# A graph-attention kernel: its prologue put in another order and divided differently among the engines

## The diff under test

In the prologue the order of several things is changed. GpSimd does the powers of the four layernorm chunks with two loads between each and the next, in place of one power, six loads, three powers. The receiving scores come from matmuls of one column, eight per chunk (`rank`), into their own PSUM columns, and their maximum is taken from there; H is made by `project` with the bias b added by a one-row matmul, in the order 0, 1, 2, and for chunk 3 after the first two attention tiles. The chunks are transposed in the order 0, 2, 1, 3. DVE keeps H of chunks 0 and 1, ACT of 2 and 3. G of chunk 0 stays with GpSimd; for the other three chunks ACT makes the product and its upper part (16 activations a chunk, `split_G`) and GpSimd the lower part (`finish_G`) after `count_edges` of steps 5, 9 and 13. ACT copies the first row vector into PSUM in two halves, where DVE copied it in one. Clock-keeping matmuls: 150 ahead of the attention become 70, and 14 and 8 are new further up.

```diff
--- before.py
+++ after.py
@@ -143,6 +143,8 @@
         H32 = flat(adj8[:, NT - T - 25:NT - T - 8, :]).bitcast(F32)[:, 0:T * A].rearrange("p (t a) -> p t a", a=A)
+        ranks = dis
+
         def c_full(q):
             return stage[:, q % (C - 1), :]
@@ -192,6 +194,7 @@
         BUFFERS = 3
         EARLY = 4
+        FINISH = (6, 10, 14)
         def weights(n):
@@ -219,6 +222,9 @@
         h0T_ready = sem("h0T_ready")
         H_psum = sem("H_psum")
         H_kept = sem("H_kept")
+        H_kept_act = sem("H_kept_act")
+        r_psum = sem("r_psum")
+        G_split = sem("G_split")
         s_psum = sem("s_psum")
         rmax_part = sem("rmax_part")
         rmax_row = sem("rmax_row")
@@ -285,7 +291,9 @@
-        H_BANK = (4, 4, 0, 4)
+        H_AREA = (0, 1, 2, 2)
+        TURNS = (0, 2, 1, 3)
+        R_COL = 420
         G_PARTS = [(0, 2), (2, R)] + [(q * R, (q + 1) * R) for q in range(1, C)]
@@ -342,14 +350,21 @@
                                at[c, t:t + 2].rearrange("t p i -> p t i")).then_inc(adj_loaded[m % LOADS], 16)
             chunk_cols = [slice(q * R, (q + 1) * R) for q in range(C)]
-            power(POW_LN0[0], rstd, 0, chunk_cols[0])
-            pool.wait_ge(x_loaded[C - 1], 16)
-            for m in range(LOADS):
-                load(m)
-            for q in range(1, C):
+            for q in range(C):
                 power(POW_LN0[q], rstd, 0, chunk_cols[q])
-
-            def make_G(part, t0, t1):
+                if q >= 1:
+                    load(2 * q - 2)
+                    load(2 * q - 1)
+
+            def finish_G(part):
+
+                t0, t1 = G_PARTS[part]
+                pool.wait_ge(G_split, part - 1)
+                nc.gpsimd.tensor_tensor(gbuf[:, t0:t1, A:A + D], H32[:, t0:t1, 0:D], gbuf[:, t0:t1, 0:D],
+                                        ALU.subtract).then_inc(g_ready, 1)
+
+            def make_G(part):
+                t0, t1 = G_PARTS[part]
                 product, high = H32[:, t0:t1, 0:D], gbuf[:, t0:t1, 0:D]
                 nc.gpsimd.tensor_tensor(product, product, gj[:, t0:t1].unsqueeze(2).broadcast_to([P, t1 - t0, D]),
                                         ALU.mult).then_inc(g_step, 1)
@@ -379,9 +394,11 @@
                         load(m + LOADS)
                     if m == EARLY:
                         pool.wait_ge(g_scaled, 1)
-                        pool.wait_ge(H_kept, C)
-                        for part, (t0, t1) in enumerate(G_PARTS):
-                            make_G(part, t0, t1)
+                        pool.wait_ge(H_kept, 1)
+                        make_G(0)
+                        make_G(1)
+                    if m in FINISH:
+                        finish_G(2 + FINISH.index(m))
                     if k >= 1:
                         count_edges(c, k)
                     if c >= 1 and k == 3:
@@ -417,21 +434,36 @@
                 ins.then_inc(h0_ready[q], 1)
             def keep_h0T(q):
-                act.wait_ge(h0T_psum, q + 1)
-                nc.scalar.activation(h0T[:, q * CW:(q + 1) * CW], area(q % 2), ACT.Copy).then_inc(h0T_ready, 1)
+                k = TURNS.index(q)
+                act.wait_ge(h0T_psum, k + 1)
+                nc.scalar.activation(h0T[:, q * CW:(q + 1) * CW], area(k % 2), ACT.Copy).then_inc(h0T_ready, 1)
             norm0(0)
             keep_h0T(0)
             norm0(1)
-            for q in range(1, C):
+            for q in TURNS[1:]:
                 keep_h0T(q)
-            act.wait_ge(shift_ready, 1)
+
+            def keep_H_act(q):
+                act.wait_ge(H_psum, q + 1)
+                nc.scalar.activation(H32[:, q * R:(q + 1) * R, 0:D],
+                                     area(H_AREA[q]).rearrange("p (t d) -> p t d", d=D), ACT.Copy).then_inc(H_kept_act, 1)
+
+            def split_G(part):
+
+                t0, t1 = G_PARTS[part]
+                for t in range(t0, t1):
+                    ins = nc.scalar.activation(gbuf[:, t, 0:D], H32[:, t, 0:D], ACT.Copy, scale=gj[:, t:t + 1])
+                for t in range(t0, t1):
+                    ins = nc.scalar.activation(H32[:, t, 0:D], H32[:, t, 0:D], ACT.Copy, scale=gj[:, t:t + 1])
+                ins.then_inc(G_split, 1)
+
             def c_exp(q):
                 act.wait_ge(s_psum, q + 1)
                 if q == C - 1:
-                    act.wait_ge(c_ready, 1)
+                    act.wait_ge(c_ready, 2)
                 nc.scalar.activation(c_full(q), area(2), ACT.Relu, bias=col(C_PBS),
                                      scale=1 - SLOPE).then_inc(c_step, 1)
                 act.wait_ge(c_step, 3 * q - 2)
@@ -441,18 +473,20 @@
                                      scale=P_SCALE * BELOW).then_inc(c_step, 1)
             def place_c(q):
-                act.wait_ge(c_ready, q + 1)
+                act.wait_ge(c_ready, q + 2)
                 wait(act, p_ready, q * T)
                 nc.scalar.activation(cbp, cb[:, q * CW:(q + 1) * CW], ACT.Copy).then_inc(c_placed, 1)
             halves_of = [slice(f * HW, (f + 1) * HW) for f in range(2)]
             act.wait_ge(s_psum, 1)
+            act.wait_ge(shift_ready, 1)
             for w in halves_of:
-                nc.scalar.activation(c_full(0)[:, w], area(0)[:, w], ACT.Relu, bias=col(C_PBS),
+                nc.scalar.activation(c_full(0)[:, w], area(2)[:, w], ACT.Relu, bias=col(C_PBS),
                                      scale=1 - SLOPE).then_inc(first_c, 1)
-            nc.scalar.activation(vj[:, :], H32[:, :, D], ACT.Exp, bias=col(C_M8R),
+            act.wait_ge(shift_ready, 2)
+            nc.scalar.activation(vj[:, :], ranks[:, :], ACT.Exp, bias=col(C_M8R),
                                  scale=1 - SLOPE).then_inc(vg_ready, 1)
-            nc.scalar.activation(gj[:, :], H32[:, :, D], ACT.Exp, bias=col(C_M2R), scale=SLOPE).then_inc(vg_ready, 1)
+            nc.scalar.activation(gj[:, :], ranks[:, :], ACT.Exp, bias=col(C_M2R), scale=SLOPE).then_inc(vg_ready, 1)
             for f, w in enumerate(halves_of):
                 act.wait_ge(first_c, f + 1)
                 nc.scalar.activation(c_full(0)[:, w], c_full(0)[:, w], ACT.Exp, scale=-1.0).then_inc(first_c, 1)
@@ -460,9 +494,20 @@
                 act.wait_ge(first_c, f + 3)
                 nc.scalar.activation(halves(cb[:, w])[:, 1, :], c_full(0)[:, w], ACT.Copy,
                                      scale=P_SCALE * BELOW).then_inc(first_c, 1)
+            for f, w in enumerate(halves_of):
+                act.wait_ge(c_ready, f + 1)
+                nc.scalar.activation(cbp[:, w], cb[:, w], ACT.Copy).then_inc(c_placed, 1)
             nc.scalar.activation(col(C_E0), col(C_NB), ACT.Exp).then_inc(scal_ready, 1)
+            keep_H_act(2)
+            act.wait_ge(g_scaled, 1)
+            act.wait_ge(H_kept, 2)
+            split_G(2)
+            keep_H_act(3)
             for q in range(1, C):
                 c_exp(q)
+                if q < C - 1:
+                    act.wait_ge(H_kept_act, q)
+                    split_G(q + 2)
             def norm1(c, rows=range(R)):
@@ -496,7 +541,7 @@
                 norm1(c)
                 act.wait_ge(h1_ready, c + 1)
                 if c == 0:
-                    act.wait_ge(c_ready, C)
+                    act.wait_ge(c_ready, C + 1)
                 dis_h(c)
             act.wait_ge(acc_free, C - 1)
             for q in range(C - 1):
@@ -598,52 +643,70 @@
             def turn_h0(q):
                 pe.wait_ge(h0_ready[q], 1)
-                if q >= 2:
-                    pe.wait_ge(h0T_ready, q - 1)
+                k = TURNS.index(q)
+                wait(pe, h0T_ready, k - 1)
                 for t in range(R):
-                    mm = pe.transpose(area(q % 2)[:, t * P:(t + 1) * P], h0[:, q * R + t, :], ident[:, :])
+                    mm = pe.transpose(area(k % 2)[:, t * P:(t + 1) * P], h0[:, q * R + t, :], ident[:, :])
                 mm.then_inc(h0T_psum, 1)
             def project(q):
-                pe.wait_ge(h0T_ready, q + 1)
                 if q == 0:
-                    pe.wait_ge(wprod_kept, 4)
+                    pe.wait_ge(h0T_ready, 3)
+                if q == 1:
+                    pe.wait_ge(h0T_ready, C)
                 if q == 2:
-                    pe.wait_ge(h0T_ready, C)
-                elif q >= 1:
-                    pe.wait_ge(H_kept, (q + 1) // 2)
-                for t in range(R):
-                    mm = pe.matmul(acc(H_BANK[q], t, A), h0T[:, (q * R + t) * P:(q * R + t + 1) * P], wtr,
+                    pe.wait_ge(first_c, 2)
+                if q == 3:
+                    pe.wait_ge(H_kept_act, 1)
+                for f in range(2):
+                    for t in range(f * RH, (f + 1) * RH):
+                        pe.matmul(area(H_AREA[q])[:, t * D:(t + 1) * D],
+                                  h0T[:, (q * R + t) * P:(q * R + t + 1) * P], wtr[:, 0:D],
+                                  start=t == f * RH, stop=False, skip_group_check=True)
```

(90 more changed lines are left out.)

## The program it belongs to

```python
h = maximum(layernorm(x), 0)
# layer 0, graph attention
H = h @ W.T + b
s = H @ a_s                 # sender score, one per row
r = H @ a_r                 # receiver score, one per column
e = leaky_relu(A * s + A * r.T, 0.2)
att = softmax(where(A > 0, e, -9e15), axis=1)
x = x + att @ H
# layer 1
h = maximum(layernorm(x), 0)
deg = clip(adj.sum(axis=1), 1)
dis = deg ** -0.5
diffusion = (dis[:, None] * adj * dis[None, :]) @ h - h
sim = h @ h.T / (norms[:, None] * norms[None, :])
attn = softmax(beta * sim * adj, axis=1)
out = x + diffusion + sigmoid(alpha) * (attn @ h - h)
```

## The kernel as it stood

| | before |
|---|---|
| time, median of three | 718.27 us |
| the profiled execution: time, span | 717.62 us, 715.4 us |
| busy, PE / DVE / ACT / POOL | 682.6 / 595.6 / 364.4 / 169.8 us |
| first attention matmul | 48.92 us |
| score matmuls of chunk 1, begin | 51.84 us |
| end of the attention (L719 begins) | 249.12 us |
| busy of PE in 49 to 60, 60 to 70, 70 to 80, 80 to 90 us | 11.00, 10.00, 10.00, 10.00 us |
| busy of PE in 90 to 100, 110 to 120, 120 to 130 us | 8.74, 7.96, 8.01 us |
| granted TensorE clock in 10 to 20, 20 to 30, 30 to 40 us | 1.00, 0.62, 0.87 |

### One profiled run, no edit

The page is one execution under the profiler, slowest core; times in us unless marked ns, Lnnn a source line. Parts: engine busy times, 40 slices in busy tenths (PEclk is TensorE's granted clock), DMA queues, the critical chain, the costliest instruction groups (busy, mean ns, idle before and its releaser), DMA issues.

```text
span 715.4 us, 20269 instructions
## 1 busy us (share of the span) xinstructions
PE 682.6 (95%) x8415; PEld 569.1 (80%) x8415; DVE 595.6 (83%) x829; ACT 364.4 (51%) x477; POOL 169.8 (24%) x164
## 2 busy tenths in 40 slices
PE   6699997998999999999999999999999999999995
PEld 5589997997988988888877777777777777777774
DVE  4778899899999965253268889999999999999997
ACT  3321301102005152111058888888888888888883
POOL 4659936928748150000000000000000000000000
PEclk9799999999999999999999999999999999999999
DMA  7931996997989002100000000001000000000000
GB/s 157 106 38 14 101 107 49 101 91 57 105 78 86 3 2 45 30 17 16 16 2 1 0 0 0 2 1 29 0 0 2 1 29 0 1 1 1 29 0 29
DMA packets 34784, 24.10 MB, mean 34 GB/s; under 512 B 9904, under 2 KB 34608, under 8 KB 34736
## 3 DMA queue, kind: packets, MB, share of 16 engines
q0 software_dynamic: 17408, 16.78, 26.4%
q1 hardware_dynamic: 17328, 6.62, 3.7%
HBM read 69.54 MB, written 2.10 MB: 100 GB/s over the span
## 4 chain that ended last, share of the span: by engine, by line
PE 69%; DVE 17%; issue 6%; POOL 3%; DMA 3%; ACT 1%; SPq 0%; DVEq 0%; ACTq 0%; POOLq 0%
PE ps L746 18%; PE ps L719 16%; PE ps L761 6%; PE ps L759 6%; PE ps L762 6%; DVE stage L1155 5%; PE ps L662 4%; PE ps L659 4%; PE ps L664 4%; DVE wt L963 4%; DVE wt L1150 3%; POOL degs L371 2%; DMA adj<-adjT 2%; DVE stage L963 1%; PE ps L597 1%
## 5 line engine op out<-in xcount | busy, mean ns | idle before, releaser
L746 PE MATMUL ps<-gbuf 128*128 128x512 f16 x768 | 186.6, 379 | 0.0
L1150 DVE SCALAR_TENSOR_TENSOR wt<-ps,sc,adj 128x1024 f32<-128x1024 f32 x128 | 164.2, 1283 | 23.4 <-DVE stage L1155 16.8
L759 PE MATMUL ps<-cbuf,stage 128*128 (+1 forms) x1024 | 182.3, 220 | 1.2 <-DVE stage L1155 1.2
L761 PE MATMUL ps<-cbuf,stage 128*128 (+1 forms) x1024 | 182.5, 222 | 0.0
L762 PE MATMUL ps<-cbuf,stage 128*128 (+1 forms) x1024 | 182.1, 219 | 0.0
L541 ACT ACTIVATE ps<-ps,sc 128x1024 f32<-128x1024 f32 x128 | 150.7, 1178 | 51.2 <-PE ps L746 50.9
L1155 DVE SCALAR_TENSOR_TENSOR stage<-wt,stage 128x1024 f16<-128x1024 f32 x128 | 155.5, 1215 | 1.5 <-ACT stage L547 1.5
L547 ACT ACTIVATE stage<-wt 128x1024 f16<-128x1024 f32 x128 | 135.4, 1058 | 27.8 <-PE ps L762 27.8
L659 PE MATMUL ps<-gbuf,wt 128*128 (+1 forms) x688 | 122.5, 220 | 7.3 <-DVE wt L963 6.9
L662 PE MATMUL ps<-gbuf,wt 128*128 (+1 forms) x688 | 122.4, 224 | 0.0
L664 PE MATMUL ps<-gbuf,wt 128*128 (+1 forms) x688 | 122.2, 220 | 0.0
(11 more groups left out here) (132 smaller groups left out, 752.7 us busy)
## 6 DMA issues: line engine op xcount, KB each, us to landing
adj<-adjT POOLq DMA_DIRECT2D x64, 256.0 KB, 9.3
res<-x SPq DMA_DIRECT2D x4, 512.0 KB, 6.7
out<-res SPq DMA_DIRECT2D x3, 512.0 KB, 3.2
out<-res SPq DMA_DIRECT2D x2, 256.0 KB, 2.3
adj<-params SPq DMA_DIRECT2D x1, 258.0 KB, 2.6
gbuf<-degs SPq DMA_TRANSPOSE x16, 2.5
adj<-WT SPq DMA_DIRECT2D x1, 64.0 KB, 2.6
```

The costliest lines, as they stand in the source:

```text
L746: mm = pe.matmul(ps[:, 2 * par + f, :], hnT[:, a, bass.ds(t * P, P)], hnT[:, b, bass.ds(c * CW + f * 512, 512)], start=(a, b) == (0, 0), s ...
L759: pe.matmul(acc(4, r, A), hi, hp[:, t, 0:A], start=first and r % BK == 0, stop=False, skip_group_check=True)
L761: pe.matmul(acc(4, r, D), hi, hp[:, t, A:A + D], start=False, stop=False, skip_group_check=True)
L1150: nc.vector.scalar_tensor_tensor(out=wt[:, par, :], in0=area(par), scalar=col(C_E0), in1=adj8[:, n, :], op0=ALU.subtract, op1=ALU.mult).th ...
```

## Timing with the edit

The edit cost 3.0% of the run time.

| | before | after |
|---|---|---|
| time, median | 718.17 us (715.76 to 718.45, 4 runs) | 740.04 us (735.23 to 741.29, 4 runs) |
| ratio | | 1.030, 95% interval 1.0249 to 1.0351 |
| span of the profiled execution | 715.4 us | 738.3 us |
| mean granted TensorE clock | 0.988 | 0.969 |
| r's maximum on all partitions (end of the one-row broadcast) | 40.6 us | 43.7 us |

The change makes the kernel 21.9 us slower. All of it has been lost by the time the scores of chunk 1 are done: TensorE is 23.6 us late there, and 23.3 us late at the end of the attention. So the search is confined to the first 77 us.

A forecast was written before the change was run, and what follows sets the result against it. An all-engine chain bounds the prologue, then TensorE from the first attention tile. 4.9 us lost against 1.8 won, plus about 1 for G, gave +4, cut to +3.3 by DVE's backlog: 721.6 us, range 716.8 to 724.6.

The forecast's parts named there:

- the price of a projection: TensorE, two projections between r's maximum and the attention: 2.05 us for sixteen passes plus two bias matmuls, 3.8 us each.
- The maximum of r 4 to 5 us earlier: Prologue: fewer loads ahead of the second power and receiving scores not waiting for every H bring it 4 to 5 us earlier.
- The powers: Prologue: six loads (4.47 us) stood ahead of the second power; now two do at a time.
- The attention near 47.3 us: Start of attention: from about 35.7 us, projections 7.6 us and 70 clock-keeping matmuls 4.0; against 49.1, a gain of 1.8.
- Given back: After two attention tiles: projection of chunk 3 (3.8 us) on a full TensorE, then ACT's PSUM copy (1.02 us); 4.9 us lost.
- late parts of G: Last chunk: sixteen activations of about 0.37 us per chunk of G end late, about 1 us more.
- The way to the other side: Prologue: earlier loads and TensorE at full clock bring attention forward 6 us instead of 1.8, ending at 716.5 us; faster: 0.2.

## Looking back

### Why the prediction was wrong

The prediction was 721.6 us (716.8 to 724.6), 3.3 us slower; measured were 740.04 us, 21.9 us slower. The direction held, the size did not.

**The step that failed** is the price of a projection: "One takes 2.05 us for its sixteen passes and, for the bias, two matmuls like the scores' (0.86 to 1.02 us each): 3.8 us". The 2.05 us came from a row at full clock, as did the scores' and the 57 ns of a clock-keeping matmul, and the prediction carried that clock over to a different sequence of work. In the kernel after a projection takes 8.0 us at half clock. Two things were mis-sized. The larger is the clock: with the same one-row bias at full clock a projection takes 4.26 us from its start to that of the next matmul. The smaller is the one-row pair, priced like a 128-row pair: with 128-row bias matmuls it is 3.58 us at full clock. The attention begins at 65.65 us in the kernel after, 16.7 us later than in the kernel before (48.92). With two edits, 128-row bias matmuls and a clock-keeping matmul ahead of every one-column matmul, it begins at 48.64 us in an execution of 719.3 us, 17.0 us earlier than in the kernel after. Of these 17.0 us 1.4 are lost before the first projection begins (30.21 against 28.78 us). The three projections ahead of the attention take 11.7 us more (24.0 against 12.3), the 70 clock-keeping matmuls 2.1 more (6.0 against 3.9), and the last one-column matmuls with the wait for the maximum of r the other 1.8.

**The maximum of r 4 to 5 us earlier**: at a clock near full, yes. With those two edits it was out at 36.1 us in the 719.3 us execution, 4.5 us earlier than before, but at 38.0 us, 2.6 us earlier, in an execution of 725.44 us whose clock fell to half between 20 and 24 us; in the kernel after it came at 43.7 us, 3.1 us later, since a projection and a set of one-column matmuls stood ahead of it at half clock. The powers moved as forecast: the second ran at 12.22 us in place of 16.39.

**The attention near 47.3 us**: 48.64 us with the two edits, against 48.92 before (the forecast counted from 49.1 us, so its gain was 1.6 us and not 1.8). Of it only 0.3 us were left, as the first half projection behind the maximum ran at half clock (3.5 us, against 1.8 us for the half that follows it). In the execution of 725.44 us nothing was left: the attention began at 51.72 us.

**Given back, 4.9 us for the projection of chunk 3 on a busy TensorE and the wait for its copy**: the mechanism was right. With the two edits and full clock the projection took 3.7 us until its last matmul had ended, and the wait 1.11 us. The scores of chunk 1 then begin 4.4 us later than before, and the attention ends 2.4 us later; moving that projection ahead of the attention, with 50 clock-keeping matmuls fewer, brought 719.79 down to 716.55 us, 3.2 us. In the kernel after the same place costs more, because the clock falls again there: the four passes of the scores take 3.33 us for 1.77.

**About 1 us for late parts of G**: 0.7 us of TensorE waiting for GpSimd, in the kernel after and with the edits. **The way to the other side**, a TensorE kept at full clock and an attention 6 us earlier, did not come. It named the clock, but as something that the change would only improve; its 716.5 us does not come out of the forecast's own terms either, by which 6 us for 1.8 make 717.4.

That the clock might be the rival in the other direction could have been read from the trace before: in the stretch from 24 to 32 us its rows show 0.50, so this prologue already loses the clock for some us. The Trainium skill, page "TensorE: Matmul & The Clock Gate", section "HAM oscillation — how this bites in real kernels", gives as its rule to avoid longer idle gaps of TensorE between matmuls. By that rule alone the kernel after should have kept full clock from 24 to 40 us, where TensorE's longest gap is 0.24 us; the trace shows 0.50 from about 30 us on, with TensorE busy 8.00 of 8.00 us from 32 to 40 us, and the measurement decides.

What stays open: why the clock stays down under one-row matmuls, and why they take longer at full clock. Whether 32 or 64 rows would hold the clock was not tried, nor whether the 1.8 us by which the kernel with both edits (719.79 us) stays above the kernel before would vanish with a clock that never falls; the runs of the edited kernels still vary with it, 717.55 us at 0.999 and 725.44 us at 0.988.

### What to carry to other kernels

Price a matmul by its row only together with the clock of its stretch, and ask for each new kind of matmul (one row, one column) whether the clock will still be granted behind it. A bias added by a row of ones has as many columns as one added by 128 rows, but here it held the clock at half and took 0.7 us more per projection at full clock: with the vector on all partitions, the identity times it gives the same sum. And work placed between the tiles of an engine without idle time is paid for: moving one projection of 3.7 us from there to just ahead of the attention gave 3.2 us.

### What the runs showed of the hardware

- One-row matmuls (1 x 512, 32-bit) don't hold TensorE's clock though the profile counts it as fully busy: 1.00 to 0.50 within ten of them, and 0.50 for 34 us in which they take half of each projection. With as many of 128 rows the clock recovers while they run: from 0.50 in 28 to 36 us to 1.00 between 37 and 38 us. At first one-row matmuls can run at full clock: one projection with them stayed at 1.00 for 4.26 us.
- The same projection at full clock takes 4.26 us with one-row bias matmuls and 3.58 us with 128-row ones; at half clock half a projection takes 4.01 us (43.60 to 47.61) and 3.58 us (41.79 to 45.37).
- One-column matmuls (128 x 1, 32-bit, 0.12 us a pass) did not bring down the clock by themselves for certain, but with a 16-bit 128-column matmul ahead of each the clock stayed at 1.00 from 20 to 34 us in two of four profiled executions that had them; in the other two it was at 0.57 to 0.59 in 20 to 24 us. From 24 to 32 us it was 1.00 in all four; in the two executions of the changed kernel without it, one with each form of the bias, it was 0.74 and 0.50 in 28 to 32 us.
- Executions of one kernel scatter with the clock: 718.42 to 728.13 us with the 128-row bias alone, in step with 0.996 to 0.982.
